# Recommender attention kernel: the first layer takes whole fp32 chunks instead of rounded high and low parts

### What does this kernel compute?

```python
e = item_emb[uv_adjacency]            # 4096 x 64 x 128
r = rating_emb[ratings]
p = user_emb[nodes]
x = relu(concatenate([e, r], -1) @ w1 + b1)
x = relu(x @ w2 + b2)
a = relu(concatenate([x, broadcast(p)], -1) @ wa1 + ba1)
a = relu(a @ wa2 + ba2)
attn = softmax((a @ wa3 + ba3)[..., 0], -1)
return einsum('nk,nkd->nd', attn, x)
```

### What was edited?

`e_hi` and `e_lo` become one fp32 tile `e`. ScalarE's copy is gone; VectorE copies `ps_t` once. The first layer is one fp32 matmul with the whole `w1` and the one-hot product. The split of `w1` at the start is gone too.

```diff
-        w1_hi, w1_lo = sb("w1_hi", [P, D], F32R), sb("w1_lo", [P, D], F32R)
...
-        e_hi, e_lo = sb("e_hi", [P, 2, TILE], F32R), sb("e_lo", [P, 2, TILE], F32R)
+        e = sb("e", [P, 2, TILE])
...
-                    if live(g, r, 0):
-                        act.wait_ge(s_t, done(g, r, 0))
-                        nc.scalar.activation(e_hi[:, r % 2, :], ps_t[:], ACT.Copy
-                                             ).then_inc(s_e_hi, 1)
...
-            split(w1_hi[:], w1_lo[:], w1_f[:, 0, :])
...
                     if live(g, r, 0):
-                        dve.wait_ge(s_e_hi, done(g, r, 0))
-                        nc.vector.tensor_tensor(e_lo[:, r % 2, :], ps_t[:], e_hi[:, r % 2, :],
-                                                ALU.subtract).then_inc(s_e_lo, 1)
+                        dve.wait_ge(s_t, done(g, r, 0))
+                        nc.vector.tensor_copy(e[:, r % 2, :], ps_t[:]).then_inc(s_e, 1)
...
                         if live(g, r, 1):
-                            pe.wait_ge(s_e_lo, done(g, r, 1))
+                            pe.wait_ge(s_e, done(g, r, 1))
...
-                        product(ps_l1[:], w1_hi[:], w1_lo[:], e_hi[:, t % 2, :], e_lo[:, t % 2, :],
-                                [(rating_st[:, t % QT, :], onehot[:, t // QT % 2, :])]
-                                ).then_inc(s_l1, 1)
+                        nc.tensor.matmul(ps_l1[:], w1_f[:, 0, :], e[:, t % 2, :],
+                                         start=True, stop=False)
+                        nc.tensor.matmul(ps_l1[:], rating_st[:, t % QT, :],
+                                         onehot[:, t // QT % 2, :], start=False, stop=True
+                                         ).then_inc(s_l1, 1)
```

More of the change, by code:

```diff
@@ L187, in build_program @@
         s_lg = sem("s_lg")
-        s_e_hi, s_x1_hi, s_x2 = sem("s_e_hi"), sem("s_x1_hi"), sem("s_x2")
+        s_e, s_x1_hi, s_x2 = sem("s_e"), sem("s_x1_hi"), sem("s_x2")
         s_a1_hi, s_a2f = sem("s_a1_hi"), sem("s_a2f")
-        s_e_lo, s_x1_lo = sem("s_e_lo"), sem("s_x1_lo")
+        s_x1_lo = sem("s_x1_lo")
         s_a1_lo, s_mul, s_sum = sem("s_a1_lo"), sem("s_mul"), sem("s_sum")
@@ L581, in _, with product @@
         def _(pe):
-            def product(dst, hi, lo, x_hi, x_lo, more=()):
-                terms = [(hi, x_hi), (lo, x_hi), (hi, x_lo), *more]
+            def product(dst, hi, lo, x_hi, x_lo):
+                terms = [(hi, x_hi), (lo, x_hi), (hi, x_lo)]
                 for k, (w, x) in enumerate(terms):
```

### What did one profiled run look like?

How to read it: one execution, slowest core, us unless ns; L and a number is a source line. 1 busy time by engine, 2 the same in 40 slices (tenths; PEclk the granted TensorE clock), 3 DMA queues, 4 the chain that set the end, 5 groups by cost and what they waited for, 6 DMA issues and landing times.

```text
span 2625.6 us, 46803 instructions
## 1 busy us (share of the span) xinstructions
PE 2364.0 (90%) x10435; PEld 1564.4 (60%) x10435; DVE 1979.2 (75%) x3357; ACT 1652.2 (63%) x2722; POOL 1952.7 (74%) x2053
## 2 busy tenths in 40 slices
PE   5799999999899999999999999999999999999897
PEld 4476665666566666566565666566666656665564
DVE  4488777777777777777777777778778777777787
ACT  4476666666666666666666666666666666666663
POOL 7777777777777777777777777777777777777772
PEclk9899999999999999999999999999999999999998
DMA  3222222222222222222222222222222222222220
GB/s 95 60 59 61 60 55 60 60 59 59 58 57 60 60 59 60 55 60 61 58 61 57 57 61 60 59 61 55 60 60 60 60 57 58 60 59 60 60 53 20
DMA packets 105389, 154.41 MB, mean 59 GB/s; under 512 B 57895, under 2 KB 67182, under 8 KB 105086
## 3 DMA queue, kind: packets, MB, share of 16 engines
q0 software_dynamic: 65568, 134.41, 20.3%
q1 hardware_dynamic: 39646, 18.43, 3.7%
HBM read 150.58 MB, written 2.10 MB: 58 GB/s over the span
## 4 chain that ended last, share of the span: by engine, by line
POOL 67%; issue 23%; PE 6%; SPq 2%; DVE 1%; POOLq 1%; DMA 1%; ACT 0%; DVEq 0%
POOL gathered L328 67%; PE ps_l L586 2%; SPq L255 1%; PE ps_a L678 1%; PE ps_a L586 1%; PE ps_t L629 1%; POOLq L342 1%; PE ps_bc L696 1%; PE ps_lg L660 0%; DMA rating_rows<-in_rating_emb 0%; DVE weighted L496 0%; SPq L250 0%; PE ps_a L680 0%; SPq L269 0%; DMA gathered<-in_item_emb,idx 0%
## 5 line engine op out<-in xcount | busy, mean ns | idle before, releaser
L328 POOL DMA_INDIRECT gathered<-in_item_emb,idx x2048 | 1951.4, 953 | 624.8 <-issue 623.3
L490 DVE TENSOR_TENSOR e_lo<-ps_t,e_hi 128x512 fp32r<-128x512 f32 x512 | 352.7, 689 | 389.8 <-ACT e_hi L379 387.4
L678 PE MATMUL ps_a<-x,wa_f 128*128 128x512 f32 x1024 | 523.4, 592 | 0.6 <-DVE a_lo L522 0.6
L522 DVE SCALAR_TENSOR_TENSOR a_lo<-ps_a,a_hi 128x512 fp32r<-128x512 f32 x512 | 353.3, 690 | 220.6 <-ACT a_hi L394 218.3
L629 PE MATMUL ps_t<-cst,gathered 128*128 128x128 f32 x2048 | 326.8, 282 | 197.9 <-DMA gathered<-in_item_emb,idx 194.0
L390 ACT ACTIVATE x<-ps_l,b_col 128x512 f32<-128x512 f32 x512 | 351.5, 687 | 198.4 <-PE ps_l L586 166.7
L379 ACT ACTIVATE e_hi<-ps_t 128x512 fp32r<-128x512 f32 x512 | 307.3, 600 | 264.0 <-PE ps_t L629 264.0
L629 PEld LDWEIGHTS ps_t<-cst,gathered 128*128 128x128 f32 x2048 | 228.5, 141 | 358.5 <-issue 315.7
L394 ACT ACTIVATE a_hi<-ps_a 128x512 fp32r<-128x512 f32 x512 | 306.3, 598 | 190.3 <-PE ps_a L680 188.1
L680 PE MATMUL ps_a<-ind,user_st 128*128 128x512 f32 x512 | 406.4, 794 | 0.0
L386 ACT ACTIVATE x_hi<-ps_l 128x512 fp32r<-128x512 f32 x512 | 305.6, 597 | 148.5 <-PE ps_l L586 148.2
(11 more groups left out here) (65 smaller groups left out, 2872.9 us busy)
## 6 DMA issues: line engine op xcount, KB each, us to landing
user_rows<-in_user_emb SPq DMA_DIRECT2D x3968, 0.5 KB
gathered<-in_item_emb,idx POOLq DMA_INDIRECT x2048
rate_raw<-in_ratings SPq DMA_DIRECT2D x128, 80.0 KB
idx<-in_edge_idx SPq DMA_DIRECT2D x128, 8.0 KB
x<-in_node_of_edge SPq DMA_DIRECT2D x1, 2048.0 KB, 13.4
out_rows_dram<-out_rows SPq DMA_DIRECT2D x32, 64.0 KB
nidx_row<-in_node_idx SPq DMA_DIRECT2D x31, 0.5 KB
w_f<-in_w SPq DMA_DIRECT2D x1, 128.0 KB, 2.1
```

The costliest lines, as they stand in the source:

```text
L328: return nc.gpsimd.indirect_dma_start(out=dst, out_offset=None, in_=table, in_offset=bass.IndirectOffsetOnAxis(ap=index, axis=0))
L490: nc.vector.tensor_tensor(e_lo[:, r % 2, :], ps_t[:], e_hi[:, r % 2, :], ALU.subtract).then_inc(s_e_lo, 1)
L522: nc.vector.scalar_tensor_tensor(a1_lo[:, k, :], ps_a1[:], 0.0, a1_hi[:, k, :], ALU.max, ALU.subtract).then_inc(s_a1_lo, 1)
L678: nc.tensor.matmul(ps_a1[:], wa1_f[:, 0, :], x2[:, t, :], start=True, stop=False)
```

### How fast was the old version?

| | before |
|---|---|
| median of 3 runs | 2631.52 us (2627.93 to 2631.96) |
| the profiled execution's own time | 2627.36 us |
| its span in the profile | 2625.6 us |
| mean granted TensorE clock | 0.991 |
| busy: TensorE (PE) | 2364.0 us, 90% |
| busy: VectorE (DVE) | 1979.2 us, 75% |
| busy: GpSimd (POOL) | 1952.7 us, 74% |
| busy: ScalarE (ACT) | 1652.2 us, 63% |
| chain of work that ended last | POOL 67%, issue 23%, PE 6%, all else 4% |

### What was predicted before the run?

The prediction took GpSimd's issuing of gathers as the bound; engine relief gives nothing and TensorE's dearer product shows about +0.4 us on 2631.5, so no change: 2631.5 us, between 2626 and 2637 us.

### Faster or slower?

Run time stayed within half a per cent, down by 0.29%.

In the first comparison the kernel after took 2621.28 us (2620.30 to 2623.72, 7 runs) and the kernel before 2629.26 us (2627.64 to 2631.96, 7 runs): a ratio of 0.9971, 95% interval 0.9960 to 0.9983. That is 8 us or 0.3% faster. I call these chips A, B and C. On which chip the first comparison ran isn't on record; it may have been one of them. On chip A the kernel after was timed only with its tiles at other addresses.

What follows compares the result with a forecast made beforehand.

Steps and rivals of the forecast that it cites:

- The step that failed: GpSimd's 2,048 item gathers: one every 1.258 us, one tile of four every 5.03 us, read from the trace before.
- GpSimd issues the gathers and sets the end: Whole span: issuing gathers bounds the kernel, with gathers and the time between them covering 2576.2 us of 2625.6 us.
- at most 0.4 us there for TensorE's dearer product: After the last gather: TensorE catches up with some five tiles at 0.07 us each, so at most 0.4 us shows.
- ScalarE's copy and VectorE's subtraction are off the path: Each tile: removing ScalarE's 0.60 us copy and replacing VectorE's 0.69 us subtraction by a copy no longer gains nothing.
- TensorE pays 0.07 us a tile for the full-precision product, and has the room: First-layer sum: 1.01 us becomes 1.08 us, 36 us in all, fitting into TensorE's wait of 0.38 us a tile.
- The rival, that the new copy stretches gathers: VectorE's copy beside gathers: 0.12 us a tile would add 61 us, about 2693 us; held unlikely, chance of slower 0.10.
- The row behind that rival: Gather beside attn_s in the kernel before: took 1.47 us instead of 0.95, read as a one-source VectorE operation stretching it.

Runs made afterwards that it cites:

- chips A, B and C: Chips of three later occasions: edited kernels ran on A (kernel before 2620.10 us); both kernels unchanged, side by side, on B (ratio 1.0002) and C (0.9990).

### Why was the prediction right about the path and wrong about the time?

- **Main cause of the measured outcome.** The forecast was no change, 2631.5 us within 2626 to 2637; the first comparison gave 2621.28 against 2629.26 us. Most of what the traces show of that is the pace of GpSimd's gathers: undisturbed gathers, those under 960 ns, took 943.9 ns after against 945.9 ns before, which is 2,048 x 2.08 ns = 4.3 us, and the last gather started 4.33 us earlier (2575.07 against 2579.40 us). This pace doesn't follow the change in any later run. The unchanged kernel before, run again on two chips, had gathers of 944.4 and 943.8 ns itself and took 2619 to 2622 us. Side by side with it there, the kernel after was at 1.0002 (0.9993 to 1.0011) on one chip and at 0.9990 (0.9981 to 0.9999) on the other.

- **The step that failed.** The prediction took the pace of the gathers, one every 1.258 us, from one trace, as something that the change can't touch and that therefore stays, and set its range around 2631.5 us. The period came out at 1.256 us. A kernel whose end is 2,048 equal steps turns a step of 2 ns into 4 us, nearly 0.2% of its time. The range also doesn't hold the plain kernel before on other occasions: its medians there were 2619.0 to 2622.4 us.

- **GpSimd issues the gathers and sets the end: held.** Gathers and the time between them filled 2576.2 of 2625.6 us before and 2571.9 of 2621.1 us after. What follows the start of the last gather took 46.2 us before and 46.0 us after in the first traces. The prediction put at most 0.4 us there for TensorE's dearer product; in the repeats that part was 45.7 us before on both chips and 46.1 and 46.0 us after, so 0.3 to 0.4 us longer, as forecast.

- **ScalarE's copy and VectorE's subtraction are off the path: held.** With ScalarE's copy put back and VectorE waiting 330.4 us for it, the kernel after took 2619.87 us beside 2620.10 us for the kernel before, a ratio of 0.9998 (0.9989 to 1.0007).

- **TensorE pays 0.07 us a tile for the full-precision product, and has the room: the room held, the price was too small by more than half.** From the start of the first layer's first product to the start of the next instruction, the median was 1.010 us before and 1.095 us after, so 0.085 us a tile. The prediction left out what lies ahead of that product: it began 0.028 us after the start of the last transpose before, and 0.109 us after it in the kernel after. A round of each, first the four transposes, then the product:

```profile
1311.49 0.65 PE L629 MATMUL ps_t<-cst,gathered 128*128 128x128 f32 x4 [0.44 <-DMA gathered<-in_item_emb,idx]
1311.90 0.48 PE L586 MATMUL ps_l<-e_hi,w_hi 128*128 128x512 f32 x1
```

```profile
1308.12 0.65 PE L622 MATMUL ps_t<-cst,gathered 128*128 128x128 f32 x4
1308.61 1.02 PE L640 MATMUL ps_l<-e,w_f 128*128 128x512 f32 x2
```

  From the start of the last transpose to the start of the instruction behind the sum the median went from 1.038 to 1.205 us, 0.167 us a tile. TensorE's wait for gathered rows fell from 191.2 to 120.6 us in a pair of traces taken on one chip, by 71 us where 36 were predicted, and its busy time rose by 68 us (2363.2 to 2430.8). All but the 0.3 to 0.4 us above was paid out of waiting and not out of the end.

- **The rival, that the new copy stretches gathers: fell.** In the first traces, after the first 150 us, the gathers over 956 ns together exceeded 944 ns by 11.6 us before and 12.0 us after; all but 0.13 and 0.05 us of that stood beside `attn_s`, `attn_w`, `shifted` (three steps of the softmax), the one-hot comparison or the user rows, and not beside the copy alone. Of the 534 gathers of the kernel after that met the copy and none of those operations, none exceeded 944 ns by more than 12 ns. The copy took 687 ns, no more than the subtraction that it replaces (689 ns). The Trainium skill, page "SBUF — State Buffer", section "Who interferes with whom", says that a VectorE instruction with at most one SBUF input, outside the 2-port modes, does not contend with GpSimd. For the copy this case agrees: begun 0.09 us ahead of a gather it leaves it at 0.94 us, and `attn_w`, with two tensors from SBUF, makes a gather 1.42 us where it began 0.13 us ahead. `attn_s` and the one-hot comparison have one SBUF input each, take 0.49 and 0.48 us, and stretch gathers too (1.07 us where `attn_s` began 0.24 us ahead); whether they run in a 2-port mode is shown by no row.

- **The row behind that rival was misread.** The prediction put the gather of 1.47 us at 2546.09 us in the kernel before down to `attn_s`, which began 0.68 us behind it. It passed over `shifted`, the step before (`expo` times `rden`), which has two SBUF inputs and began 0.05 us ahead of the gather:

```profile
2546.04 0.69 DVE L570 TENSOR_TENSOR shifted<-expo,rden 128x512 f32<-128x512 f32 x1
```

  In all ten traces of this case together, after the first 150 us of each, this step lengthened each of the 89 gathers ahead of which it began by 0.045 us or more and into which it still ran for 0.15 us, and none of the 582 at which it began later, 278 of them with `attn_s` begun behind the gather's start. One of these, in the kernel before:

```profile
2224.90 0.95 POOL L328 DMA_INDIRECT gathered<-in_item_emb,idx  x1 [0.30 <-issue]
...
2224.90 0.72 DVE L570 TENSOR_TENSOR shifted<-expo,rden 128x512 f32<-128x512 f32 x1
2225.66 0.49 DVE L573 TENSOR_SCALAR attn_s<-shifted,cst 128x512 fp32r<-128x512 f32 x1
```

  As `attn_s` follows `shifted` at a fixed distance, no trace has it at 0.68 us without `shifted` ahead; that `shifted` is the cause is read from these counts and wasn't tested alone.

- **Address changes: no effect where they were tried.** On one chip the work of before at the tile addresses of after took 2620.54 us, and the work of after at the addresses of before 2620.68 us, beside 2620.10 us for the kernel before. The first difference didn't appear on that chip, so this doesn't say what placement did on the first occasion.

- **What stays open.** In the first comparison the medians differ by 8.0 us, and the profiled spans by only 4.5 us; the other 3.5 us have no trace. What made the gathers of the kernel before 2 ns longer there, in its trace, is not known either: a property of that chip, how that execution was loaded, or an effect of the change that shows only there. The trace of the kernel before is of an execution of 2627.36 us that isn't among the seven runs, so it isn't shown that the two traces were taken side by side. No later occasion had gathers of 946 ns, so it couldn't be taken apart. An effect of the change of up to 0.2% isn't excluded by the later comparisons, whose lowest interval begins at 0.9981.

### What carries over to other kernels?

Where one engine's row of equal steps fills the span, relief of the others is worth nothing or next to it, however large their share: here 299 us of ScalarE's work was removed for 0 to 0.1% in the repeats. A result of 0.3% in such a kernel can be the pace of those steps on one occasion; before it is put down to the change, compare the length of an undisturbed step in the two traces, look whether it differs already ahead of the first changed work, and repeat the pair on another chip. The same work at another moment can cost more than the change saves: watch what stands beside the steps that came out long, and look at what began ahead of such a step before what began during it.

### What did the runs show of the hardware?

- **Beginning ahead of a gather.** `attn_w`, a VectorE operation of 0.74 us on two tensors in SBUF, lengthens a gather ahead of which it began by about 0.08 us or more: by what is left of it when the gather starts, less about 0.13 us. One kernel had three rounded products and one rounded copy made by VectorE, with no copy on ScalarE. In it this border parts all 52 `attn_w` near the start of a gather: 23 lengthened it, by 0.48 to 0.53 us, and 29 did not. In the kernel after, `attn_w` stretched two gathers from only 0.075 and 0.079 us ahead, and for `shifted`, as told above, the border is at 0.045 us. An operation just inside the border pays itself: begun 0.05 to 0.07 us ahead of a gather that kept its 0.94 us, `attn_w` took 0.77 to 0.80 us. The Trainium skill, page "SBUF — State Buffer", section "🔬 SBUF: two separate sides", says that whichever of the two engines starts first gets the shared ports for its whole instruction. This agrees in the main at the start of a gather, with 0.48 us lost where `attn_w` began 0.13 us ahead and nothing lost where it began 0.10 us behind.

- **Beginning behind it.** That rule doesn't hold to the gather's end here. Over all ten traces, after the first 150 us, the one-hot comparison (0.48 us) began 0.38 to 0.465 us behind the start of 169 gathers, and every one of them grew, by 0.03 to 0.12 us; begun 0.50 to 0.72 us behind, it lengthened none of 90. One of them in the kernel after, a gather of 1.05 us:

```profile
1308.09 1.05 POOL L327 DMA_INDIRECT gathered<-in_item_emb,idx  x1 [0.30 <-issue]
...
1308.54 0.48 DVE L452 TENSOR_SCALAR onehot<-rate_raw,cst 128x512 fp32r<-128x512 int32 x1
```

- So the phase between two engines is worth more here than the work of one. With the same VectorE operations in nearly the same length, the gathers took 1959.2 us in the kernel with three rounded products and 1945.1 us in the kernel after on another chip; 9.8 of these 14.1 us are `attn_w` (11.3 against 1.5 us).

- The pace of one and the same indirect gather differed from occasion to occasion: undisturbed 945.9, 944.4 and 943.8 ns in the unchanged kernel before, with 305 ns between two of them each time.
